# A recommendation tower on one core: a third streamed table, another order of the first phase, and a second layer with samples on partitions

## The chip, the cores and the metric

The kernel runs on 1 core of one Trainium2 chip. The metric is the device time of the program in microseconds (us). The runs are compared by their medians, and the profile is that of one further execution.

## The reference

There are 2048 samples, 39 tables and 39 ids per sample. Each looked-up row of 64 numbers is reduced to its sum, so a sample has 39 numbers; the products of all 741 pairs and 16 dense features go through a perceptron of three layers.

```python
e = jnp.stack([tbl_0[ids[:, 0]], ..., tbl_38[ids[:, 38]]], axis=1)   # 2048 x 39 x 64
s = jnp.sum(e, axis=-1)
z = s[:, _ROW] * s[:, _COL]                 # the 741 pairs i < j
h = jnp.concatenate([z, dense_ctx], axis=1)
h = jnp.maximum(h @ W_top1 + b_top1, 0.0)   # 757 x 512
h = jnp.maximum(h @ W_top2 + b_top2, 0.0)   # 512 x 256
y = h @ W_top3                              # 256 x 1
```

Of the 39 tables 29 have 1000 or 1250 rows, 7 have 12500 and 3 have 125000.

## The kernel before

**Samples.** 16 tiles of 128 samples; two tiles make a step (`STEPS = 8`, `TT = 2`), four a quad (`QUADS = 4`, 512 samples). Quad 2 is steps 4 and 5, quad 3 is steps 6 and 7.

**Three ways to a row's sum.** The ten tables over 1250 rows can be gathered: GpSimd issues one indirect DMA per tile and table (L482), 136 in all, into one of two slots of `rows`; VectorE reduces them (`row_sums`, L608). The 29 small tables are loaded whole, in nine groups (`NQ = 9`), one piece of 1 MB each (`load_piece`, L417). Their row sums make a table of 128 partitions (low part of the row number along the free axis, high part on partitions); TensorE does the sums of pieces 1 to 8 (`sum_on_tensor`, L975; `turn_sums`, L986; the copy between them is ScalarE's, L827), and VectorE splits and places them (L553 to L562). Last, up to four tables of 12500 rows are *streamed*: loaded whole in four strips each, two in use for quad 2 and four for quad 3 (`STREAMED = (0, 0, 2, 4)`), and looked up instead of gathered. VectorE sums three strips of each (`sum_strip`, L573), ScalarE the strip `SCALAR_STRIP = 1`, a row at a time (L834); `split_stream` (L582, L584) makes the table.

**A look-up** of one group (or streamed table) for one quad is a *unit*: `select_inputs` (TensorE, L955) gives `a`, ScalarE's Relu makes `onehot` (L790), `select` (TensorE, two matmuls, L964) picks the sums by the first digit, `keep` (VectorE, L602) masks with the second digit in `low_spread` or `high_spread`, and `collect` (TensorE, L995) adds over partitions into `looked_ps`, 32 partitions for each quad. The result is copied (L795), turned back (`turn_first` L1003, `turn_rest` L1012, `turn_back` L1021) and placed into `s` (L801).

**The first phase** (`turns`, 36 of them) does all small groups: four quads of each of groups 0 to 5, then quad 0 of groups 6, 7, 8 (turns 24, 25, 26; `FIRST_DONE` is 26), then their other quads. A group's collects are issued together (`batches`), two turns after its last unit; turns 24, 25 and 26 are each a batch of their own. `turn_first` stands at turn 30. ScalarE's turns 28 to 33 also make the rounded W1 (`w1_high`, L806), VectorE makes its remainders (`w1_low`, L743), two of them in turns 30 and 31, one after the second `zt_low`, three after the third, and then that of W2 (L778).

**The steps.** In step g TensorE multiplies the first layer of samples g (L1054; products are made of three matmuls, high by high, high by low, low by high), transposes z of step g+1 (L1030, after VectorE's `pairs`, L639), multiplies the second layer into `h2_ps`, starts the first layer of g+1 (`head`), and multiplies with W3 (L1190). ScalarE makes the rounded parts (L844, L856), the Relu of the second layer (L895) and the copy of y (L913); VectorE the remainders (L647, L662). Step 2 has two units between its matmuls, step 4 has four (`ask`, `look`). The last step (7) is done by rows, with samples on partitions: L1087, with `last_y` (L674, L677, L682) on VectorE.

**Order in a step.** All orders are written out by hand. VectorE in step g (0 to 3): first strip of table g, row sums of step g+1 tile 0, kept, h1_low, row sums tile 1, kept, pairs, h1_low, three `zt_low`, the other two strips of table g, split of table g. ScalarE: a quarter of the rows of its strip ahead of `h1_high`, two more quarters behind it, the last quarter behind y. A strip's load on SP (L466) waits until the strip six places before it in `strips` has been summed (`PIECE_SLOTS = 6`); the first six wait for the pieces, W1 and W2 that lie there.

**Queues at the start.** SP: ids, coefficients, `low_ids`, piece 0, constants, piece 1; then it waits for `low_written` (low_dram is written from ScalarE's queue, L919) and issues the nine spreads (L433) with the other pieces between them.

Of the kernel before, what the change touches and what calls it, by code (L numbers as in the profile page):

```python
# [31 lines left out]
P = 128  # L32
B = 2048
T = B // P
# [8 lines left out]
K1 = 6  # L43
# [18 lines left out]


# [11 lines left out]
STREAM_LOW = P  # L75
STREAM_ROWS = -(-12500 // STREAM_LOW)

STREAMED = (0, 0, 2, 4)
X = max(STREAMED)

STRIPS = ((0, 25), (25, 50), (50, 74), (74, STREAM_ROWS))
# [64 lines left out]

VECTOR_STRIPS = {g: [(g, k) for k in range(len(STRIPS)) if k != SCALAR_STRIP] for g in range(X)}
SCALAR_STRIPS = {g: [g] for g in range(X)}
TABLES_IN_STEP = {g: [g] for g in range(X)}


def build(nc, ids, ids_T, dense, tables, small_rows, stream_rows, coef, const, w1, w2, b2, w3, rows_of_2, out):
# [8 lines left out]
    with ExitStack() as ctx:  # L161
# [86 lines left out]
        back_rest = looked_ps[:, 0:QT * AHEAD * LANES].rearrange("p (k h f) -> p k h f", k=QT, f=LANES)  # L248
        back_ps = looked_ps[:, 0:QT * LANES].rearrange("p (k f) -> p k f", f=LANES)
# [62 lines left out]
        last_h2_done, last_h2_steps = sem("last_h2_done"), sem("last_h2_steps")  # L312
        h2_done, h2_made, y_done, y_made = sem("h2_done"), sem("h2_made"), sem("y_done"), sem("y_made")
# [57 lines left out]
        W1_HIGH_TURN = 28  # L371
        W1_TURNS = range(30, 32)
# [7 lines left out]
        vector_strips = [strip for g in VECTOR_STRIPS for strip in VECTOR_STRIPS[g]]  # L380
        scalar_tables = [i for g in SCALAR_STRIPS for i in SCALAR_STRIPS[g]]
# [5 lines left out]
        def strip_use(strip):  # L387

            slot = strip_slot(strip)
            before = sum(n % PIECE_SLOTS == slot for n in range(NQ))  # L390
            return 16 * (before + strips.index(strip) // PIECE_SLOTS + 1)

# [3 lines left out]
        def _(sp):  # L396
# [73 lines left out]
            sp.wait_ge(y_made, STEPS - 1 + TT)  # L470
# [31 lines left out]
        def _(dve):  # L502
# [181 lines left out]

            def step(g):
# [7 lines left out]

                mine = VECTOR_STRIPS[g] if g in VECTOR_STRIPS else []

                def strips_of(first, last):
                    for strip in mine[first:last]:
                        sum_strip(strip)

                late = g + 2 == STEPS  # L700
                if late:
# [10 lines left out]
                    zt_low_of(1)  # L712
                    for t in range(TT):
                        last_h1_low(t)
                        if t > 0:
                            dve.wait_ge(rows_of_2_in, 16)
# [56 lines left out]
            w1_low(len(W1_TURNS))  # L773
            zt_low(0, "first", 2)
            for c in range(len(W1_TURNS) + 1, K1):
                w1_low(c)
# [7 lines left out]
        def _(act):  # L784
# [7 lines left out]
            def copy_looked(first, last, count):  # L792

                act.wait_ge(collected, count)
                nc.scalar.activation(looked_T[first:last, :], looked_ps[first:last, :], ACT.Copy).then_inc(  # L795
                    looked_copied, 1)
# [62 lines left out]
            def step(g):  # L859
                nxt = 1 - g % 2  # L860
                found = len(STEP_UNITS[g]) if g in STEP_UNITS else 0
                strip_rows = [(i, row) for i in (SCALAR_STRIPS[g] if g in SCALAR_STRIPS else [])
                              for row in range(SCALAR_ROWS)]
# [9 lines left out]
                late = g + 2 == STEPS  # L873
                hots(0, 1)
# [17 lines left out]
                act.wait_ge(h2_done, g + 1)  # L892
                for m in range(M2):
                    from_ = sel_ps[:, 0:NB] if late and m else h2_ps[:, m * NB:(m + 1) * NB]
                    nc.scalar.activation(h2[:, m, :], from_, ACT.Relu,  # L895
                                         bias=b2_sb[:, m:m + 1]).then_inc(h2_made, 1)
# [15 lines left out]
                act.wait_ge(y_done, g + 1)  # L912
                nc.scalar.activation(y[:, g * TT:(g + 1) * TT], h2_ps[:, 0:TT], ACT.Copy).then_inc(y_made, 1)  # L913
# [37 lines left out]
        def _(pe):  # L951
# [38 lines left out]
            def collect(n, group, first, last):  # L990
# [4 lines left out]
                nc.tensor.matmul(looked_ps[group * LANES:(group + 1) * LANES, :],  # L995
                                 const_sb[0:count, start:start + LANES], kept[0:count, n % KEPT_RING, :],
                                 start=first, stop=last).then_inc(collected, 1)

            def turn_first():

                pe.wait_ge(looked_copied, 1)
                for k in range(QT):
                    last = nc.tensor.transpose(back_first[:, k, :], looked_T[0:LANES, k * P:(k + 1) * P],  # L1003
                                               ident[0:LANES, 0:LANES])
                last.then_inc(back_done, 1)

            def turn_rest():

                lanes = LANES * AHEAD
                pe.wait_ge(looked_copied, 2)  # L1010
# [5 lines left out]
            def turn_back(g):  # L1016

                lanes = LANES * min(len(STEP_UNITS[g]), QT)
                pe.wait_ge(looked_copied, 3 + with_units.index(g))
# [93 lines left out]
            def step(g):  # L1113
# [41 lines left out]
                if not late:  # L1155
# [3 lines left out]
                    transpose_z(g + 1, nxt, 1, nxt)  # L1159
                pe.wait_ge(w2_split, 1)  # L1160
                pe.wait_ge(h1_lo_made, 2 * g + 1)
                second_layer(0, 0)
                if late:
                    second_layer(1, 0, late)
                    transpose_z_of(0)
                pe.wait_ge(h1_lo_made, 2 * (g + 1))
                second_layer(0, 1)
                if not late:
                    transpose_z(g + 1, nxt, 2, nxt)
                    second_layer(1, 0)  # L1170
                collect_step()
                second_layer(1, 1, late)
# [4 lines left out]
                if late:  # L1177
# [6 lines left out]
                    pe.wait_ge(h2_made, M2 * (STEPS - 1))  # L1184
                    last_second_layer(0)
                    last_turn(1)
                pe.wait_ge(h2_made, M2 * (g + 1))
                for t in range(TT):
                    for m in range(M2):
                        last = nc.tensor.matmul(h2_ps[:, t:t + 1], h2[:, m, t * P:(t + 1) * P],  # L1190
                                                w3_sb[:, m:m + 1], start=(m == 0), stop=(m == M2 - 1))
                last.then_inc(y_done, 1)
# [18 lines left out]
            for n, (q, h) in enumerate(turns):  # L1211
# [32 lines left out]
                if n - 2 in batches:  # L1244
                    pe.wait_ge(kept_made, n - 1)
                    for m in batches[n - 2]:
                        collect(m, turns[m][1], turns[m][0] == 0, turns[m][0] == NQ - 1)
# [115 lines left out]
```

## Time and profile before

| | us |
|---|---|
| median of 3 runs (lowest, highest) | 206.38 (206.19, 206.89) |
| the profiled execution | 205.23 |
| its span, first to last instruction | 203.4 |
| TensorE busy | 181.4 |
| GpSimd busy | 134.9 |
| VectorE busy | 123.5 |
| ScalarE busy | 97.0 |

The busy times are of the span. Matmuls are pipelined and their ends are modelled, so TensorE's share is read together with the gaps in its timeline. An idle time in a row stands in square brackets ahead of the instruction that ended it, with what released it.

### The profile page before, as it was taken

What the parts mean: (1) busy time and instruction counts of PE and PEld (TensorE: products, weight loads), DVE (VectorE), ACT (ScalarE), POOL (GpSimd) and SP (SyncE); (2) the same over time, 40 slices, a digit from 0 to 9 for tenths busy, and PEclk for the clock granted to TensorE, in tenths of its full rate; (3) what the DMA queues carried; (4) which work ended last, traced back from release to release, by engine and by line L of the source; (5) the groups of instructions that cost most, each with busy time, mean ns of one, the idle gap of its engine ahead of it and who ended that gap; (6) DMA issues with size and microseconds to landing.
All of it is one profiled execution on the core that took longest, in us unless ns stands there. A gap on an engine that the chain in (4) does not pass through costs nothing.

```text
span 203.4 us, 3433 instructions
## 1 busy us (share of the span) xinstructions
PE 181.4 (89%) x1238; PEld 141.7 (70%) x1238; DVE 123.5 (61%) x203; ACT 97.0 (48%) x348; POOL 134.9 (66%) x144
## 2 busy tenths in 40 slices
PE   0859899999999757999799999989969999999993
PEld 0733254444425337999799879989857999999882
DVE  2275557774648977568968965878567146046225
ACT  3554255444469361757748745946414314123330
POOL 3777777777777877877877777777778777720000
PEclk9999999999999997999999999999999999999999
DMA  5968999999991147912963961711111111100000
GB/s 157 307 217 276 342 338 391 387 335 349 263 367 49 26 119 246 331 35 60 407 246 85 411 218 29 234 25 26 29 26 19 29 26 26 29 13 0 0 3 2
DMA packets 12358, 32.94 MB, mean 162 GB/s; under 512 B 3374, under 2 KB 4758, under 8 KB 11190
## 3 DMA queue, kind: packets, MB, share of 16 engines
q1 hardware_dynamic: 7846, 28.20, 40.1%
q0 software_dynamic: 4352, 4.47, 9.7%
q8 instruction: 10, 0.16, 0.3%
q10 hardware_dynamic: 144, 0.07, 0.1%
q14 instruction: 6, 0.05, 0.1%
HBM read 32.64 MB, written 0.08 MB: 161 GB/s over the span
## 4 chain that ended last, share of the span: by engine, by line
POOL 53%; PE 22%; issue 17%; DMA 3%; DVE 3%; ACT 0%; DVEq 0%
POOL rows L482 53%; PE h_ps L1054 12%; PE h_ps L1087 4%; DMA ids_sb<-in_ids 2%; PE zt_ps L1030 1%; DMA rows<-in_tbl,ids_sb 1%; PE h_ps L1190 1%; PE zt_ps L1087 1%; DVE z L639 1%; DVE kept L602 1%; PE sel_ps L1087 1%; PE sel_ps L1054 1%; PE looked_ps L995 0%; PE looked_ps L1104 0%; PE zt_ps L1044 0%
## 5 line engine op out<-in xcount | busy, mean ns | idle before, releaser
L482 POOL DMA_INDIRECT rows<-in_tbl,ids_sb x136 | 134.1, 986 | 43.7 <-issue 41.1
L1054 PE MATMUL h_ps<-zt_hi,w_hi 128*128 128x256 f32 x168 | 48.0, 286 | 3.0 <-DVE w_lo L743 3.0
L1054 PE MATMUL h_ps<-zt_lo,w_hi 128*128 128x256 f32 x168 | 47.5, 283 | 0.0
L1054 PE MATMUL h_ps<-zt_hi,w_lo 128*128 128x256 f32 x168 | 47.4, 282 | 0.0
L1054 PEld LDWEIGHTS h_ps<-zt_hi,w_hi 128*128 128x128 f32 x168 | 32.3, 192 | 4.5 <-DVE w_lo L743 4.1
L1054 PEld LDWEIGHTS h_ps<-zt_lo,w_hi 128*128 128x128 f32 x168 | 32.4, 193 | 0.3
L1054 PEld LDWEIGHTS h_ps<-zt_hi,w_lo 128*128 128x128 f32 x168 | 32.2, 192 | 0.0
L602 DVE SCALAR_TENSOR_TENSOR kept<-low_spread,const_sb,h_ps 96x512 f32<-96x512 uint8 (+1 forms) x24 | 17.7, 743 | 10.8 <-PE h_ps L964 10.8
L834 ACT ACTIVATE piece<-piece 128x64 f32<-128x64 f32 x100 | 24.0, 245 | 0.0
L662 DVE SCALAR_TENSOR_TENSOR h_lo<-h_ps,h_hi 128x512 fp32r<-128x512 f32 x14 | 9.6, 688 | 21.5 <-ACT h_hi L856 21.5
L790 ACT ACTIVATE onehot<-a_ps 128x512 fp32r<-128x512 f32 x24 | 14.3, 594 | 14.6 <-PE a_ps L955 14.1
L573 DVE TENSOR_REDUCE strip_sums<-piece 128x24 f32<-128x1536 f32 (+1 forms) x12 | 20.8, 1765 | 0.0
L856 ACT ACTIVATE h_hi<-h_ps 128x512 fp32r<-128x512 f32 x14 | 8.3, 596 | 25.7 <-PE h_ps L1054 25.7
L834 ACT ACTIVATION_READ_ACCUMULATOR piece<-piece 128x1 f32 x100 | 19.1, 191 | 0.0
L647 DVE TENSOR_TENSOR zt_lo<-zt_ps,zt_hi 128x512 fp32r<-128x512 f32 x20 | 13.1, 685 | 7.4 <-ACT zt_hi L844 7.3
L844 ACT ACTIVATE zt_hi<-zt_ps 128x512 fp32r<-128x512 f32 x20 | 11.2, 597 | 12.3 <-PE zt_ps L1030 12.3
L964 PE MATMUL h_ps<-onehot,table 128*96 128x512 f32 (+1 forms) x48 | 15.6, 407 | 0.5 <-DVE table L562 0.5
L1054 PE MATMUL h_ps<-h_hi,w_hi 128*128 128x256 f32 x52 | 16.0, 307 | 0.0
L995 PE MATMUL looked_ps<-kept,const_sb 96*32 96x512 f32 (+2 forms) x84 | 14.8, 603 | 0.5 <-DVE kept L602 0.5
L639 DVE TENSOR_TENSOR z<-s 128x741 f32<-128x741 f32 (+2 forms) x18 | 14.6, 843 | 0.3
L1054 PE MATMUL h_ps<-h_hi,w_lo 128*128 128x256 f32 x52 | 14.5, 278 | 0.0
L1054 PE MATMUL h_ps<-h_lo,w_hi 128*128 128x256 f32 x52 | 14.4, 278 | 0.0
(125 smaller groups left out, 295.9 us busy)
## 6 DMA issues: line engine op xcount, KB each, us to landing
piece<-in_small SPq DMA_DIRECT2D x9, 1024.0 KB, 14.2
piece<-in_stream SPq DMA_DIRECT2D x8, 800.0 KB, 8.0
piece<-in_stream SPq DMA_DIRECT2D x8, 768.0 KB, 7.1
rows<-in_tbl,ids_sb POOLq DMA_INDIRECT x136, 2.4
piece<-in_w SPq DMA_DIRECT2D x2, 768.0 KB, 18.5
low_spread<-low_dram SPq DMA_DIRECT2D x6, 192.0 KB, 6.2
low_spread<-low_dram SPq DMA_DIRECT2D x3, 256.0 KB, 17.9
piece<-in_w SPq DMA_DIRECT2D x1, 512.0 KB
```

The source lines that it names most:

```text
L482: nc.gpsimd.indirect_dma_start(out=rows[:, slot, t, f * D:(f + 1) * D], out_offset=None, in_=tables[f], in_offset=bass.IndirectOffsetOnAxi ...
L573: nc.vector.tensor_reduce(strip_sums[:, i, first:last], piece[:, slot, 0:(last - first) * D].rearrange("p (r d) -> p r d", d=D), axis=AX.X ...
L602: nc.vector.scalar_tensor_tensor(out=kept[0:count, n % KEPT_RING, :], in0=spread, scalar=const_sb[0:count, own:own + 1], in1=bank_[0:count ...
L639: nc.vector.tensor_tensor(z[:, slot, t:t + 1, first * NF:last * NF].rearrange("p t (d i) -> p t d i", i=NF), s[:, now, 0:NF].unsqueeze(2). ...
L647: nc.vector.tensor_tensor(zt_lo[:, part], zt_banks[banks, c][:, :], zt_hi[:, part].bitcast(f32), ALU.subtract).then_inc(zt_lo_made, 1)
L790: nc.scalar.activation(onehot[:, n % HOT_RING, :], bank_[:, :], ACT.Relu).then_inc(onehot_made, 1)
L834: nc.scalar.activation(there, there, ACT.Copy, accum_out=strip_sums[:, i, first + row:first + row + 1]).then_inc(strip_row_summed, 1)
L844: nc.scalar.activation(zt_hi[:, 2 * c * NB:2 * (c + 1) * NB], zt_banks[banks, c][:, :], ACT.Copy).then_inc(zt_hi_made, 1)
L964: last = nc.tensor.matmul(bank_[0:count, :], part, onehot[:, n % HOT_RING, :], start=(half == 0), stop=(half == 1))
L995: nc.tensor.matmul(looked_ps[group * LANES:(group + 1) * LANES, :], const_sb[0:count, start:start + LANES], kept[0:count, n % KEPT_RING, : ...
L1054: last = nc.tensor.matmul(out_ap, lhs[a][:, k, m * P:(m + 1) * P], rhs[b][:, k * NB:(k + 1) * NB], start=(k == 0 and (a, b) == terms[0]), ...
L1087: last = nc.tensor.matmul(out_ap, lhs[a][:, k * NB + t * P:k * NB + (t + 1) * P], rhs[b][:, k, :], start=(k == 0 and (a, b) == terms[0]), ...
```

## The change

- Quad 2 gets a third streamed table (`STREAMED = (0, 0, 3, 4)`): its two steps gather seven tables for each tile instead of eight, and step 2 has three units.
- The strips are cut at 26, 46, 72 instead of 25, 50, 74: ScalarE's has 20 rows instead of 25, VectorE's have 26. Strips and splits are spread over steps 0 to 3 by written lists, with places at the beginning, middle and end of a step. ScalarE's rows too: 24 in each of steps 0 to 2, 8 in step 3.
- Pieces 1 to 3 are queued on SP ahead of the wait for `low_written`; spreads 0 and 1 are issued from ScalarE's queue, in its turn 2; SP issues the others, a piece between them.
- The collects of turns 24, 25, 26 are issued together in turn 28, to three column groups of another bank (`first_rest_ps`), and `turn_first` adds the four groups by a matmul with `fold` over 128 partitions. ScalarE copies both banks first.
- `w1_high` in turns 24 to 29, `w1_low` in turns 26 to 31, none after.
- Steps 4, 5 and 6 do the second layer by rows (`second_rows`): the halves of `h2_ps` are tiles of samples, VectorE adds b2, and applies Relu and W3 in the step after (`rows_out`), ScalarE sums over the row by an accumulating copy (VectorE for step 6). The matmuls with W3, the Relu on ScalarE and the copy of y stay for steps 0 to 3.

```diff
-STREAMED = (0, 0, 2, 4)
+STREAMED = (0, 0, 3, 4)
-STRIPS = ((0, 25), (25, 50), (50, 74), (74, STREAM_ROWS))
+STRIPS = ((0, 26), (26, 46), (46, 72), (72, STREAM_ROWS))
-VECTOR_STRIPS = {g: [(g, k) for k in range(len(STRIPS)) if k != SCALAR_STRIP] for g in range(X)}
-SCALAR_STRIPS = {g: [g] for g in range(X)}
-TABLES_IN_STEP = {g: [g] for g in range(X)}
+VECTOR_STRIPS = {0: ([(0, 0), (0, 2)], [(0, 3)], [(1, 0), (1, 2)]),
+                 1: ([(1, 3)], [], [(2, 0), (2, 2)]),
+                 2: ([(2, 3)], [], [(3, 0), (3, 2)]),
+                 3: ([(3, 3)], [], [])}
+SCALAR_STRIPS = {0: [(0, 0, 20), (1, 0, 4)], 1: [(1, 4, 20), (2, 0, 8)], 2: [(2, 8, 20), (3, 0, 12)],
+                 3: [(3, 12, 20)]}
+SPLITS = {1: ([0], [], [1]), 2: ([], [2], []), 3: ([], [], [3])}
...
-            parts = [numbers] if q < LAST else [numbers[:1], numbers[1:]]
-            for part in parts:
-                batches[part[-1]] = part
+            part = numbers if q < LAST else numbers[1:]
+            batches[part[-1]] = part
+        batches[FIRST_DONE] = [FIRST_DONE - 2, FIRST_DONE - 1, FIRST_DONE]
-        W1_HIGH_TURN = 28
-        W1_TURNS = range(30, 32)
+        W1_HIGH_TURN = 24
+        W1_TURNS = range(26, 32)
...
-            load_piece(1)
+            for n in range(1, PIECES_FIRST):
+                load_piece(n)
             sp.wait_ge(low_written, 16)
-            for q in range(NQ):
-                sp.dma_start(low_spread[0:unit_rows(q), q, :],
-                             low_dram[START[q]:START[q] + WIDTH[q], :].unsqueeze(0).broadcast_to(
-                                 (SMALL_LOW, WIDTH[q], T * P))).then_inc(low_in[q], 16)
-                if 1 <= q and q + 1 < NQ:
-                    load_piece(q + 1)
+            for q in range(SPREADS_FIRST, NQ):
+                sp.dma_start(low_spread[0:unit_rows(q), q, :], spread_of(q)).then_inc(low_in[q], 16)
+                if PIECES_FIRST <= q + 2 < NQ:
+                    load_piece(q + 2)
...
+            def rows_out(g, reduce=False):
+                dve.wait_ge(h2_done, g + 1)
+                before = TT * (g - ROWS_FROM)
+                if g == ROWS_FROM:
+                    dve.wait_ge(rows_of_2_in, 16)
+                if before:
+                    dve.wait_ge(y_made, ROWS_FROM + before)
+                for t in range(TT):
+                    from_ = sel_ps[:, 0:N2] if g + 2 == STEPS and t else h2_ps[:, t * N2:(t + 1) * N2]
+                    nc.vector.tensor_tensor(h2[:, t, :], from_, b2_w3_rows[:, 0, :], ALU.add).then_inc(rows_added, 1)
+                for t in range(TT):
+                    dve.wait_ge(rows_added, before + t + 1)
+                    nc.vector.scalar_tensor_tensor(out=h2[:, t, :], in0=h2[:, t, :], scalar=0.0,
+                                                   in1=b2_w3_rows[:, 1, :], op0=ALU.max,
+                                                   op1=ALU.mult).then_inc(rows_scaled, 1)
...
+                if g > ROWS_FROM:
+                    rows_out(g - 1)
...
-                strips_of(0, 1)
+                sum_strips(begin)
...
                 h1_low(g, 0)
+                sum_strips(middle)
...
+                split_tables(split_middle)
                 kept_of(1, 2)
                 double(g + 1)
                 pairs(g + 1, nxt, 0)
+                split_tables(split_pairs)
                 kept_of(2, 3)
...
-                strips_of(1, len(mine))
-                if g in TABLES_IN_STEP:
-                    for i in TABLES_IN_STEP[g]:
-                        split_stream(i)
+                sum_strips(end)
+                split_tables(split_end)
...
                 if n == 2:
                     coefs(COEF_FIRST, NU)
+                    act.wait_ge(low_written, 16)
+                    for q in range(SPREADS_FIRST):
+                        nc.scalar.dma_start(low_spread[0:unit_rows(q), q, :], spread_of(q)).then_inc(low_in[q], 16)
...
                 if n == FIRST_DONE + 4:
+                    copy_looked(0, P, FIRST_DONE + 1, first_rest_ps)
+                    act.wait_ge(looked_copied, 1)
                     copy_looked(0, LANES, FIRST_DONE + 1)
...
-                    last = nc.tensor.transpose(back_first[:, k, :], looked_T[0:LANES, k * P:(k + 1) * P],
-                                               ident[0:LANES, 0:LANES])
+                    last = nc.tensor.matmul(back_first[:, k, :], looked_T[:, k * P:(k + 1) * P], fold,
+                                            start=True, stop=True)
...
+            def second_rows(t, half, apart=False):
+                to = sel_ps[:, 0:N2] if apart and t else h2_ps[:, t * N2:(t + 1) * N2]
+                last = by_rows(to, (h1_hi, h1_lo), (w2_hi, w2_lo), M1, range(2 * half, 2 * half + 2), t)
+                if t == TT - 1 and half:
+                    last.then_inc(h2_done, 1)
```

## Rows read from the trace of the kernel before

**Rows 1.** The page: busy time by engine; chain that ended last, by engine.
```profile
PE 181.4 (89%) x1238; PEld 141.7 (70%) x1238; DVE 123.5 (61%) x203; ACT 97.0 (48%) x348; POOL 134.9 (66%) x144
...
POOL 53%; PE 22%; issue 17%; DMA 3%; DVE 3%; ACT 0%; DVEq 0%
```

**Rows 2.** The chain of waits in order of time: start us, us, what.
```profile
28.02 0.94 POOL rows L482
...
146.71 2.47 DMA rows<-in_tbl,ids_sb
...
149.81 0.74 DVE kept L602
...
160.56 0.87 PE h_ps L1190 x8
...
174.16 0.96 PE h_ps L1190 x8
```

**Rows 3.** TensorE's timeline: start us, us, instruction, [idle before, releaser].
```profile
21.97 1.07 PE L975 MATMUL zt_ps<-piece,const_sb 128*32 128x512 f32 x8 [0.66 <-DMA piece<-in_small]
...
77.42 0.38 PE L1054 MATMUL h_ps<-zt_hi,w_hi 128*128 128x256 f32 x1 [2.22 <-DVE w_lo L743]
...
86.48 1.03 PE L1030 MATMUL zt_ps<-ident,z 128*128 128x128 f32 x8
...
101.33 1.09 PE L1030 MATMUL zt_ps<-ident,z 128*128 128x128 f32 x8 [1.27 <-DVE z L639]
...
117.23 1.09 PE L1030 MATMUL zt_ps<-ident,z 128*128 128x128 f32 x8
...
134.00 1.10 PE L1030 MATMUL zt_ps<-ident,z 128*128 128x128 f32 x8 [0.77 <-DVE z L639]
...
150.69 0.68 PE L964 MATMUL sel_ps<-onehot,stream_table 128*98 128x512 f32 x2 [1.80 <-DVE kept L602]
```

**Rows 4.** Timelines of ScalarE's queue, VectorE and SP's queue, 6 to 35 us.
```profile
6.53 0.34 ACTq L919 DMA_DIRECT2D low_dram<-kept  x1
...
10.11 2.35 DVE L540 TENSOR_REDUCE sums<-piece 128x16 f32<-128x1024 f32 x2 [3.76 <-DMA piece<-in_small]
...
14.68 1.28 SPq L433 DMA_DIRECT2D low_spread<-low_dram  x2
...
17.69 0.74 DVE L602 SCALAR_TENSOR_TENSOR kept<-low_spread,const_sb,sel_ps 96x512 f32<-96x512 uint8 x1 [3.48 <-DMA low_spread<-low_dram]
...
34.55 0.82 DVE L608 TENSOR_REDUCE s<-rows 128x10 f32<-128x640 f32 x1 [0.21 <-DMA rows<-in_tbl,ids_sb]
```

**Rows 5.** TensorE's timeline, collects of four units and of one.
```profile
35.84 1.06 PE L995 MATMUL looked_ps<-kept,const_sb 96*32 96x512 f32 x8
...
41.56 1.07 PE L995 MATMUL looked_ps<-kept,const_sb 96*32 96x512 f32 x8
...
56.19 1.04 PE L995 MATMUL looked_ps<-kept,const_sb 128*32 128x512 f32 x2
```

**Rows 6.** Loads of strips (L466) issued from 93 to 100 us.
```profile
DMA to landing us min/median/max: 4.4/5.2/6.0
```

**Rows 7.** Timelines of VectorE, ScalarE and GpSimd, 74 to 186 us.
```profile
74.87 0.69 DVE L647 TENSOR_TENSOR zt_lo<-h_ps,zt_hi 128x512 fp32r<-128x512 f32 x1 [1.49 <-ACT zt_hi L844]
...
90.73 3.40 DVE L573 TENSOR_REDUCE strip_sums<-piece 128x24 f32<-128x1536 f32 x2
...
92.84 0.17 ACT L913 ACTIVATE y<-h_ps 128x2 f32<-128x2 f32 x1 [1.14 <-PE h_ps L1190]
...
165.38 0.69 DVE L662 SCALAR_TENSOR_TENSOR h_lo<-h_ps,h_hi 128x512 fp32r<-128x512 f32 x1 [6.81 <-ACT h_hi L856]
...
178.41 0.95 POOL L482 DMA_INDIRECT rows<-in_tbl,ids_sb  x1 [0.30 <-issue]
...
185.41 0.60 DVE L608 TENSOR_REDUCE s<-rows 128x5 f32<-128x320 f32 x2
```

**Rows 8.** Stretch of 1 us: PE, PEld, DVE, ACT, POOL busy; granted clock; DMA; GB/s.
```profile
79.00:80.00 1.00, 1.00 (x7) 1.00 (x7) 1.00 (x1) 0.00 (x0) 0.69 (x2) 0.50 0.79 314
```

More of the change, by code:

```diff
@@ L61 @@
 PIECE_SLOTS = 6
+PIECES_FIRST = 4
+SPREADS_FIRST = 2
 ON_TENSOR = tuple(range(1, 9))
@@ L379, in build @@
         strips = [(i, k) for i in range(X) for k in range(len(STRIPS))]
-        vector_strips = [strip for g in VECTOR_STRIPS for strip in VECTOR_STRIPS[g]]
-        scalar_tables = [i for g in SCALAR_STRIPS for i in SCALAR_STRIPS[g]]
+        vector_strips = [strip for g in VECTOR_STRIPS for part in VECTOR_STRIPS[g] for strip in part]
+        scalar_tables = list(range(X))
         SCALAR_ROWS = STRIPS[SCALAR_STRIP][1] - STRIPS[SCALAR_STRIP][0]
@@ L391, in strip_use, with spread_of @@
             return 16 * (before + strips.index(strip) // PIECE_SLOTS + 1)
+        def spread_of(q):
+            return low_dram[START[q]:START[q] + WIDTH[q], :].unsqueeze(0).broadcast_to((SMALL_LOW, WIDTH[q], T * P))
         block = ctx.enter_context(nc.Block())
@@ L692, in kept_of, with sum_strips, split_tables @@
                         keep(unit_of_step[g] + j, sel_ps)
-                mine = VECTOR_STRIPS[g] if g in VECTOR_STRIPS else []
-                def strips_of(first, last):
-                    for strip in mine[first:last]:
+                begin, middle, end = VECTOR_STRIPS[g] if g in VECTOR_STRIPS else ([], [], [])
+                split_middle, split_pairs, split_end = SPLITS[g] if g in SPLITS else ([], [], [])
+                def sum_strips(which):
+                    for strip in which:
                         sum_strip(strip)
+                def split_tables(which):
+                    for i in which:
+                        split_stream(i)
                 late = g + 2 == STEPS
+                if g > ROWS_FROM:
+                    rows_out(g - 1)
                 if late:
@@ L861, in step @@
                 found = len(STEP_UNITS[g]) if g in STEP_UNITS else 0
-                strip_rows = [(i, row) for i in (SCALAR_STRIPS[g] if g in SCALAR_STRIPS else [])
-                              for row in range(SCALAR_ROWS)]
+                strip_rows = [(i, row) for i, first, last in (SCALAR_STRIPS[g] if g in SCALAR_STRIPS else [])
+                              for row in range(first, last)]
                 def hots(first, last):
@@ L873, in step @@
                 late = g + 2 == STEPS
+                if g > ROWS_FROM:
+                    for t in range(TT):
+                        at = (g - 1) * TT + t
+                        act.wait_ge(rows_scaled, at + 1 - ROWS_FROM * TT)
+                        nc.scalar.activation(h2[:, t, :], h2[:, t, :], ACT.Copy,
+                                             accum_out=y[:, at:at + 1]).then_inc(y_made, 1)
                 hots(0, 1)
@@ L891, in step @@
                     copy_looked(0, LANES * min(found, QT), unit_of_step[g] + found)
[L892 to L896, printed above, removed]
+                if g < ROWS_FROM:
+                    act.wait_ge(h2_done, g + 1)
+                    for m in range(M2):
+                        nc.scalar.activation(h2[:, m, :], h2_ps[:, m * NB:(m + 1) * NB], ACT.Relu,
+                                             bias=b2_sb[:, m:m + 1]).then_inc(h2_made, 1)
                 if found:
@@ L988, in turn_sums, with collect @@
                 last.then_inc(sums_turned, 1)
-            def collect(n, group, first, last):
+            def collect(n, group, first, last, to=looked_ps):
                 u, _ = units[n]
@@ L1183, in step @@
                     last_first_layer(1, range(3, K1))
-                    pe.wait_ge(h2_made, M2 * (STEPS - 1))
+                    pe.wait_ge(rows_added, TT * (STEPS - 1 - ROWS_FROM))
                     last_second_layer(0)
                     last_turn(1)
[L1187 to L1192, printed above, removed]
+                if g < ROWS_FROM:
+                    pe.wait_ge(h2_made, M2 * (g + 1))
+                    for t in range(TT):
+                        for m in range(M2):
+                            last = nc.tensor.matmul(h2_ps[:, t:t + 1], h2[:, m, t * P:(t + 1) * P],
+                                                    w3_sb[:, m:m + 1], start=(m == 0), stop=(m == M2 - 1))
+                    last.then_inc(y_done, 1)
                 if late:
@@ L1246, in _ @@
                     for m in batches[n - 2]:
-                        collect(m, turns[m][1], turns[m][0] == 0, turns[m][0] == NQ - 1)
+                        collect_turn(m)
             pe.wait_ge(onehot_made, len(turns))
@@ L1253, in _ @@
                     for m in batches[last]:
-                        collect(m, turns[m][1], turns[m][0] == 0, turns[m][0] == NQ - 1)
+                        collect_turn(m)
             pe.wait_ge(w1_split, W1_HALF)
```

51 lines of the change are left out of this document (33 added, 18 removed).

## Prediction

> **How the profile is read, and what bounds the kernel.** First the page: TensorE is busy in 89% of the span, but the chain that ended last lies on GpSimd for 53% and on TensorE for 22% [rows 1]. Both are true, of different parts. Next the chain in order of time: the gathers follow each other every 1.25 us up to the one issued at 146.71, its data land 2.47 us later, VectorE resumes at 149.81, and from 153 us on the chain is almost all TensorE [rows 2]. Last, TensorE's own timeline, read for its idle time [rows 3]: 0.66 us at 21.97 (a piece), 2.22 at 77.42 (the low part of W1), 1.27 at 101.33 and 0.77 at 134.00 (z late from VectorE), 1.80 at 150.69 (a kept that stands behind row sums, which wait for the gather). Elsewhere TensorE is back to back. So the end is set by TensorE's queue: what is taken from it between 22 and 195 us counts, work on another engine counts only where it makes one of these waits, and GpSimd counts only at 150 us. The end of the gathers is no bound yet: the last is issued at 178.41 and used at 185.41, after the 2.47 us of a landing some 4 us of slack [rows 2, 7].
>
> I walk through the change in the order of time. Signs are changes of the end.
>
> **1. Start: pieces 1 to 3 are queued before the spreads, spreads 0 and 1 go from ScalarE's queue.** Now SP issues the first spread at 14.68, the first kept starts on it at 17.69, 3.0 us later, on quiet DMA engines [rows 4]. TensorE's piece sum at 21.97 follows that kept by 4.28 us, 0.66 of them waiting for piece 2 [rows 3, 4]. After that every round of four turns repeats in 5.72 us (the collects at 35.84 and 41.56 [rows 5]), so a shift here goes to the end. Sooner pieces remove the 0.66. But pieces 1 to 3 are 3 MB behind a piece that lands at 10.1 us [rows 4], and at the 340 GB/s or so that the page has for the loaded stretch behind it they keep the engines full to about 20 us, just when the first spread is wanted. What does load do to another queue's transfer? The twentieth gather is issued at 28.02 to 28.96 under load, and VectorE gets its rows at 34.55: 5.6 us, against 2.47 quiet, so +3.1 [rows 2, 4]. The write of low_dram, issued at 6.53, released SP only at 14.68 [rows 4]. I take low_dram 0.6 us later (15.3), and a landing 5.9 us after: 21.2. That is 3.5 later, less 0.66: **+2.9**. Bounds: -0.7 (no load felt) and +4.2 (write 1.6 later, full 3.1, and a share of bandwidth). Behind the waiting ScalarE stand onehot 3 and the first copy of sums; both have until about 18 us, so a second or two there costs nothing.
>
> The Trainium skill ("Trainium Kernel Development and Optimization", Key Constraints) says that transfers from SP, ScalarE and GpSimd run on the same 16 engines and interleave, and that issuing from several saves issue time only. It speaks against a private lane for the spreads; the late gather agrees. With a private lane this term would be -0.7, by the rule some plus.
>
> **2. Joint collects and W1 sooner.** A collect costs TensorE the same 1.04 us with two instructions as with eight (1.07) [rows 5]. Three turns (24 to 26) each had their own; together they cost one: -2.0 at most. Against it: the first turn back becomes eight instructions over 128 rows instead of four over 32 (about +0.5), it waits for two ScalarE copies in a row instead of one (+0.6, partly hidden), and VectorE has six W1 subtractions of 0.7 in turns 26 to 31 where it had two. These turns then go at VectorE's pace, some 1.3 us, and the last turns already do. I take -1.3 for the last kept (bounds 0 and -2.0). After it, TensorE waited until 77.42 for the fourth to sixth W1 piece. Without these it waits for zt_lo, which VectorE starts at 74.87 and ends at 75.56 [rows 7]: -1.8. Together **-3.1**, bounds -1.8 and -4.0. W1's loads are queued ahead of the strips and sooner than now, so I see no wait for them in ScalarE's turns 24 to 29.
>
> **3. Step 0.** Now the granted clock is 0.50 of full speed in a stretch from 79 us, after the idle time at 77.42 [rows 8]; that is the 1.2 GHz level, and it costs some 1.8 us. A shorter gap may save the clock, but not time: VectorE now sums three strips before z of step 1 (three times 1.84, scaled from 1.74 for 24 rows), and z is ready about 9.25 us after the step's start where it was used 9.06 after it (86.48) [rows 3]. **+0.2**.
>
> **4. Step 1: the wait that I expect to decide.** Strip (1,3) is now summed at the start of step 1, ahead of the row sums. Its slot is that of (0,1), ScalarE's strip. ScalarE sums rows 18 and 19 of that strip only after its y copy of step 0, at 92.84 [rows 7]. So the slot is free at 93.5, SP issues, and a strip takes at least 4.4 us to land [rows 6]: 98.0. VectorE, with (1,0) and (1,2) from 90.73, is there at 94.4 [rows 7]. It waits 3.6 us, sums to 99.85, and then has what took it 4.2 us from its row sums at 97.12 to z at 101.33, and the split of table 0 (0.6): 104.6. Behind the waiting VectorE are row sums, h1_low, z, and TensorE for z. **+3.3**, of which I take 3.2; bounds +1 (landing in 2 us) and +4. TensorE's gap becomes 4.5 us. Gaps of 2.2 us at 77.42 were followed by the half clock, gaps of 1.8 us at 150.69 were not. I take a half-clock stretch like the first: **+1.4**, bounds 0 and +1.8.
>
> The Trainium skill ("TensorE: Matmul & The Clock Gate", Part 1) says that the gate passes all pulses or half of them, by how busy the array has lately been. The row at 79 us agrees. If the gate ignored this gap, the term would be 0.
>
> **5. Third streamed table.** Four gathers go, 5.0 us of GpSimd. Step 2 gets a third look: inputs, two selects (0.8 us of TensorE; the collect is shared), a kept (0.7) and a split (0.5) on VectorE between the two halves of z, and the look waits for the split. By VectorE's order z of step 3 (now 117.23 [rows 3]) moves by split 0.5, select 0.6 and kept 0.65: **+1.7**, bounds +0.8 (TensorE's work alone) and +2.4. In step 3 VectorE has one strip fewer to do around the split and no 2.9 us wait for ScalarE: the gap at 134.00 goes, **-0.8**. In step 4 the gather lands 5.0 us sooner, at 144.2, ahead of where VectorE asks (3.0 us before the row sum at 149.2, behind which the kept of 149.81 stands), so the 1.80 goes, and some 0.2 of the next wait, for z: **-2.0**. If the kernel were over 2 us earlier there, the gather would bind again.
>
> **6. Second layer by rows, steps 4 to 6.** Same matmuls in number and size. The product with W3 goes: 0.87 in step 4, 0.96 in step 5 [rows 2]; that of step 6 lies in the wait for the last h1_low and gives nothing. **-1.8**. The adds, scalings and reductions fall on VectorE where it idles 6.81 us in step 5 [rows 7], as long in step 6 and some 3 us in the tail; at about 0.42 each (two per step and kind) they are hidden. ScalarE swaps two Relus for two accumulating copies, early in the step, before its 3 us wait. Without that cover this would cost up to 2 us.
>
> **Sum:** 2.9 - 3.1 + 0.2 + 3.2 + 1.4 + 1.7 - 0.8 - 2.0 - 1.8 = +1.7. Span 203.4 to 205.1; the profiled execution 205.23 to 206.9; it stands 1.15 under the median of the runs, 206.38, so the forecast is 208.1.
>
> **Rivals.**
> A. *The forecast*: both new waits, 208.1 (its own range 207.0 to 209.5). Chance 0.30.
> B. *The start is not delayed*: the first spread lands at 17.7 to 19 because the small packets pass. For it: low_dram's packets were served while piece 1 ran. Against: the late gather. Term 1 is -0.7: 204.5. It decides from a landing before 19.5, where the sum turns negative. Chance 0.20.
> C. *Strip (1,3) is no wait*: ScalarE's rows or the landing come sooner than I read, the terms of 4 fall: 203.5. Against: the order of ScalarE's code and 4.4 us. 0.10.
> D. *Both B and C*: 199.9. The gathers allow it, their slack is 4 + 5.0 us. 0.10.
> E. *The clock holds through the long gap*: 206.7, no change to tell. 0.15, with what else ends there.
> F. *Worse*: the start waits too and its gap of over 4 us also brings the half clock (+1.5), or the spread lands at the bound: 210.5. 0.15.
>
> Within 0.3% (0.6 us) is about what a measurement of this kernel can tell from no change. Faster: B, C, D, 0.40. Same: E, 0.15. Slower: A, F, 0.45. The range, 201.0 to 211.0, leaves out most of D and the tail of F. The single likeliest value is A's.
>
> **What the profile after will show.** The first kept near 21 us (B: 18). The last kept of the first phase moves by term 1, less 1.3. No wait for w_lo. In step 1 VectorE idle some 3.6 us ahead of its fourth strip, released by a DMA, and TensorE idle 4.5 us ahead of z, with a granted clock of 0.5 behind it. z of step 3 some 17.6 us behind z of step 2 (15.9 now), and 19 with the half clock. No wait over 1 us at the look of step 4. 132 gathers. Steps 5 and 6 shorter by 0.9 each. Most likely to make me wrong: load that the spreads do not feel, or a clock that holds.

## The result: slower, by more than forecast

The changed kernel takes 212.18 us in the median of 4 runs (209.20 to 212.41), the kernel before 206.28 beside it (204.82 to 206.89): a ratio of 1.023, 95% interval 1.016 to 1.030, so it is slower, clear of the noise. Two of the four, 212.41 and the profiled 212.39, count as slow runs (over 1.5% above the fastest) and are left out of the ratio; the others, 209.20 and 211.97, have a mean of 210.6, and that of 211.97 has the same mean granted clock as the profiled one, 0.943. The profiled execution's span is 210.6, which is 7.2 more than the 203.4 of before. The direction was the forecast's; the size was not: the sum gave +1.7 us and 208.1. The median of the four lies 1.2 us above the upper end of the range, 211.0, the mean of those two 0.4 below it.

The page of the changed kernel answers to [rows 1]: busy time by engine, the chain by engine, then the granted clock in 40 slices of 5.3 us.

```profile
PE 182.3 (87%) x1223; PEld 143.3 (68%) x1223; DVE 129.4 (61%) x218; ACT 92.3 (44%) x309; POOL 131.4 (62%) x140
...
PEclk9976758999999999999985999999999999999999
...
PE 71%; DMA 12%; DVE 11%; issue 3%; ACT 2%; DVEq 0%
```

GpSimd has left the chain (53% before): the gathers set nothing now. TensorE's clock is at half from about 13 to 20, 23 to 34 and 109 to 116 us. Before, only the stretch near 80 us was slow [rows 8].

Now the chain of the changed kernel, in order of time (start, us, what):

```profile
6.53 9.12 DMA low_dram<-kept
15.67 8.61 DMA low_spread<-low_dram
24.30 0.03 DVE kept L619
```

The write of low_dram takes 9.1 us, and the first spread 8.6 us from issue to landing; in the kernel before it took 3.0 [rows 4]. The same in the timelines, ScalarE's queue first, then VectorE, then TensorE's next lookup:

```profile
15.67 1.55 ACTq L980 DMA_DIRECT2D low_spread<-low_dram  x2
```

```profile
24.30 0.74 DVE L619 SCALAR_TENSOR_TENSOR kept<-low_spread,const_sb,sel_ps 96x512 f32<-96x512 uint8 x1 [10.01 <-DMA low_spread<-low_dram]
```

```profile
25.10 1.17 PE L1020 MATMUL sel_ps<-onehot,table 128*96 128x512 f32 x2 [4.69 <-DVE kept L619]
```

The first kept is 6.6 us later than at 17.69. TensorE's timeline from the first layer on, to be laid beside [rows 3]:

```profile
82.94 0.36 PE L1119 MATMUL h_ps<-zt_hi,w_hi 128*128 128x256 f32 x1 [1.32 <-DVE zt_lo L664]
...
91.91 1.09 PE L1095 MATMUL zt_ps<-ident,z 128*128 128x128 f32 x8 [1.31 <-DVE z L656]
...
109.70 1.97 PE L1095 MATMUL zt_ps<-ident,z 128*128 128x128 f32 x8 [3.92 <-DVE z L656]
...
129.75 1.10 PE L1095 MATMUL zt_ps<-ident,z 128*128 128x128 f32 x8 [0.73 <-DVE z L656]
...
145.35 1.04 PE L1095 MATMUL zt_ps<-ident,z 128*128 128x128 f32 x8
...
162.29 1.09 PE L1095 MATMUL zt_ps<-ident,z 128*128 128x128 f32 x8
...
177.00 1.03 PE L1095 MATMUL zt_ps<-ident,z 128*128 128x128 f32 x8
```

These rows, each less the matching one of before, give the shift at each step: +5.5 at 82.94, +5.4, +8.4, +12.5, +11.4, +9.1, +8.2, and +7.2 for the transposes of the last step. The 3.92 us gap answers to VectorE's wait for strip (1, 3). Its slot is freed by ScalarE's rows of strip (0, 1), the last two of which stand behind the copy of y. ScalarE's copy of y, SP's load behind it, and VectorE's wait:

```profile
98.29 0.17 ACT L964 ACTIVATE y<-h_ps 128x2 f32<-128x2 f32 x1 [1.14 <-PE h_ps L1263]
```

```profile
98.96 0.33 SPq L483 DMA_DIRECT2D piece<-in_stream  x1
```

```profile
103.39 1.89 DVE L590 TENSOR_REDUCE strip_sums<-piece 128x26 f32<-128x1664 f32 x1 [3.59 <-DMA piece<-in_stream]
```

and behind it stands the slow clock (columns as in [rows 8]):

```profile
110.00:112.00 2.00, 2.00 (x11) 2.00 (x10) 0.76 (x2) 0.90 (x2) 1.40 (x2) 0.50 1.01 399
```

### The profile page after: what moved, and what is told of

It reads as the page before. It is cut to its first block, busy times and chain, and to the rows that moved or that the text cites. A ratio compares the mean times of both kernels' runs of the same rounds, so it can differ in the third digit from the quotient of the medians.

```text
span 210.6 us, 3383 instructions
## 1 busy us (share of the span) xinstructions
PE 182.3 (87%) x1223; PEld 143.3 (68%) x1223; DVE 129.4 (61%) x218; ACT 92.3 (44%) x309; POOL 131.4 (62%) x140
## 4 chain that ended last, share of the span: by engine, by line
PE 71%; DMA 12%; DVE 11%; issue 3%; ACT 2%; DVEq 0%
PE h_ps L1119 26%; PE h_ps L1158 7%; PE looked_ps L1051 5%; PE zt_ps L1095 5%; PE h_ps L1020 5%; DMA low_dram<-kept 4%; DMA low_spread<-low_dram 4%; PE zt_ps L1031 4%; PE sel_ps L1020 4%; PE a_ps L1011 3%; DVE z L656 3%; DVE strip_sums L590 2%; PE h_ps L1011 2%; DMA piece<-in_stream 2%; PE zt_ps L1042 2%
## 5 line engine op out<-in xcount | busy, mean ns | idle before, releaser
L499 POOL DMA_INDIRECT rows<-in_tbl,ids_sb x132 | 130.5, 989 | 43.4 <-issue 39.3
L1119 PEld LDWEIGHTS h_ps<-zt_lo,w_hi 128*128 128x128 f32 x168 | 31.5, 188 | 0.3
L590 DVE TENSOR_REDUCE strip_sums<-piece 128x26 f32<-128x1664 f32 x12 | 22.1, 1877 | 3.6 <-DMA piece<-in_stream 3.6
L878 ACT ACTIVATE piece<-piece 128x64 f32<-128x64 f32 x80 | 19.2, 247 | 2.8 <-DMA piece<-in_stream 2.8
L1095 PE MATMUL zt_ps<-ident,z 128*128 128x128 f32 x80 | 12.4, 297 | 7.2 <-DVE z L656 6.0
L619 DVE SCALAR_TENSOR_TENSOR kept<-low_spread,const_sb,sel_ps 96x512 f32<-96x512 uint8 (+1 forms) x12 | 8.9, 740 | 15.0 <-DMA low_spread<-low_dram 10.0
L1020 PE MATMUL h_ps<-onehot,table 128*96 128x512 f32 (+1 forms) x48 | 17.0, 438 | 0.6 <-DVE table L579 0.6
L1095 PEld LDWEIGHTS zt_ps<-ident,z 128*128 128x128 f32 x80 | 9.9, 152 | 8.7 <-DVE z L656 7.1
L878 ACT ACTIVATION_READ_ACCUMULATOR piece<-piece 128x1 f32 x80 | 15.4, 192 | 0.0
L1020 PE MATMUL sel_ps<-onehot,table 128*96 128x512 f32 (+1 forms) x24 | 8.7, 446 | 7.5 <-DVE kept L619 4.7
```

What stands on the lines that cost most here:

```text
L499: nc.gpsimd.indirect_dma_start(out=rows[:, slot, t, f * D:(f + 1) * D], out_offset=None, in_=tables[f], in_offset=bass.IndirectOffsetOnAxi ...
L590: nc.vector.tensor_reduce(strip_sums[:, i, first:last], piece[:, slot, 0:(last - first) * D].rearrange("p (r d) -> p r d", d=D), axis=AX.X ...
L619: nc.vector.scalar_tensor_tensor(out=kept[0:count, n % KEPT_RING, :], in0=spread, scalar=const_sb[0:count, own:own + 1], in1=bank_[0:count ...
L878: nc.scalar.activation(there, there, ACT.Copy, accum_out=strip_sums[:, i, first + row:first + row + 1]).then_inc(strip_row_summed, 1)
L1020: last = nc.tensor.matmul(bank_[0:count, :], part, onehot[:, n % HOT_RING, :], start=(half == 0), stop=(half == 1))
L1095: last = nc.tensor.transpose(zt_banks[banks, c][:, (k * TT + t) * P:(k * TT + t + 1) * P], z[:, parity, t, (2 * c + k) * P:(2 * c + k + 1) ...
```

## The experiments

"Best" below is e5_both, the edits of e1_start and e4_strip together; E1 to E10 are the runs by number. Each ratio is taken to executions of the kernel before made beside that run, whose medians are 205.79 us (25 executions; e1, e2, e4, e5), 205.94 (7; e3, e6, e7, e8) and 205.85 (7; e9, e10), not to the 206.28 of the first line. Spans are those of one profiled execution each.

| run | median us (n) | ratio to before, 95% interval | span |
|---|---|---|---|
| before | 206.28 (4) | | 203.4 |
| changed | 212.18 (4) | 1.023 (1.016 to 1.030) | 210.6 |
| e1_start | 203.97 (10) | 0.993 (0.989 to 0.997) | 201.8 |
| e4_strip | 205.76 (10) | 1.001 (0.997 to 1.005) | 204.8 |
| e5_both (best) | 198.69 (4) | 0.967 (0.961 to 0.973) | 197.9 |
| e2_quiet | 204.36 (10) | 0.996 (0.991 to 1.000) | 202.4 |
| e3_one_queue | 210.13 (4) | 1.019 (1.012 to 1.026) | 208.9 |
| e6_newstart | 212.28 (4) | 1.028 (1.022 to 1.035) | 209.0 |
| e7_two_tables | 203.62 (4) | 0.988 (0.982 to 0.993) | 201.5 |
| e8_columns | 201.59 (4) | 0.976 (0.970 to 0.982) | 200.1 |
| e9_w1_late | 201.68 (4) | 0.980 (0.972 to 0.988) | 198.8 |
| e10_strip_end | 202.45 (4) | 0.984 (0.979 to 0.990) | 198.6 |

### The start put back

```
-            for n in range(1, PIECES_FIRST):
-                load_piece(n)
+            load_piece(1)
             sp.wait_ge(low_written, 16)
-            for q in range(SPREADS_FIRST, NQ):
+            for q in range(NQ):
...
-                if PIECES_FIRST <= q + 2 < NQ:
-                    load_piece(q + 2)
+                if 1 <= q and q + 1 < NQ:
+                    load_piece(q + 1)
```
and ScalarE's wait and two spreads at its turn 2 are gone.

> The changed kernel with the order of the start put back: one piece ahead of the wait for the digits, all six spreads on SP's queue, one piece behind each. Theory A (the load of pieces 1 to 3 is what holds the first spread back, 8.6 us from its issue against 3.0): the first kept is back near 17.7 us, the last near 70, the span shrinks by 7 to 9 us to about 202, a gain of the median to 203 to 205. Rival (the joint collects, the sooner W1 split or the half clock of the first 33 us cost that time, not the order of the transfers): the first kept comes back but the last kept stays above 75 us and the span above 207.

VectorE in this run:

```profile
18.26 0.74 DVE L618 SCALAR_TENSOR_TENSOR kept<-low_spread,const_sb,sel_ps 96x512 f32<-96x512 uint8 x1 [4.55 <-DMA low_spread<-low_dram]
...
70.24 0.74 DVE L618 SCALAR_TENSOR_TENSOR kept<-low_spread,const_sb,h_ps 96x512 f32<-96x512 uint8 x1 [0.17 <-PE h_ps L1016]
```

The first kept is 6.0 us sooner than in the changed kernel, the last 7.8 (there 78.07), the span 8.8. So the order of the start costs 6.0 us by the landing and 1.8 more in the turns, where the changed kernel has the granted clock at 0.50 from 24 to 32 us and this run has 1.00 throughout the turns. That the clock is the cause of the 1.8 is read from the two traces, not tested by itself. The other 1.0 falls in step 2, below. Theory A holds, the rival falls.

### Load or queue

E2 keeps the spreads on ScalarE's queue, but pieces 2 and 3, and all that SP issues behind them, wait until spread 0 has landed; E3 keeps the pieces first, but all spreads are on SP's queue behind them.

```
 e2:         load_piece(1)
             sp.wait_ge(low_in[0], 16)
             load_piece(2)
             load_piece(3)

 e3:         for n in range(1, PIECES_FIRST):
                 load_piece(n)
             sp.wait_ge(low_written, 16)
             for q in range(NQ):      # and no spread on ScalarE's queue
```

> The changed kernel with spreads 0 and 1 still issued from ScalarE's queue at its turn 2, but with pieces 2 and 3 requested by SP only when spread 0 has landed. Theory A (the load of the pieces delays the spread): the time from issue to landing of the first spread falls from 8.6 us to 3 to 4 us, the first kept comes at 18 to 20 us, and the span shrinks by 4 to 7 us. Rival (ScalarE's queue, its late turn or its own two transfers are slow by themselves): the first spread still lands at 23 us or later.

> The changed kernel with pieces 1 to 3 still requested first, but all spreads on SP's queue behind them. Theory A (what counts is the bytes in flight ahead of the spread): the first spread lands at 20 to 24 us, the first kept comes there too, and the span stays within 3 us of the changed kernel's 210.6. Rival (the second queue gets the small share, the one queue would be quick): the first kept at 18 to 19 us and the span at 203.

The chain of E2, then that of E3:

```profile
15.18 3.13 DMA low_spread<-low_dram
```

```profile
15.68 7.39 DMA low_spread<-low_dram
```

Same queue as in the changed kernel and no load: 3.1 us instead of 8.6. Other queue and the load: 7.4. So it is the load that counts, and the queue adds at most 1.2 us to it. E3's first kept comes at 23.10 and its span is 208.9, as theory A had it. The load is more than the pieces requested first: while spread 0 is on its way in the changed kernel, SP issues five more spreads and four more pieces from 15.67 to 21.2 us, and E2 holds these back too. No run separates the two.

```profile
15.67 0.65 SPq L452 DMA_DIRECT2D low_spread<-low_dram  x1
16.36 0.59 SPq L435 DMA_DIRECT2D piece<-in_small  x1
```

The windows of the DMA view show how (queue: packets, MB, share of the 16 engines). In the changed kernel, from 17 to 18 us, behind the spread's issue at 15.67, and from 22 to 23 us:

```profile
q1 hardware_dynamic: 45, 0.34, 87.2%
q0 software_dynamic: 21, 0.03, 8.8%
...
q1 hardware_dynamic: 32, 0.19, 74.6%
q10 hardware_dynamic: 31, 0.06, 24.1%
```

and in E2 from 17 to 18 us:

```profile
q10 hardware_dynamic: 147, 0.27, 70.4%
q0 software_dynamic: 32, 0.03, 13.5%
```

Under the load of SP's queue (q1), ScalarE's queue (q10) has no packet from 17 to 18 us, and from 19 us on some 30 a microsecond with a quarter of the engines' time; alone it moves 147. The Trainium skill ("DMA: Bandwidth & Descriptors", Queues, rings and completion order) says that each DMA engine takes turns between the queues that have work, a packet at a time. The stretch at 22 us, where the two queues move 32 and 31 packets, agrees with it; the stretch before 19 us does not show it. Why nearly nothing of q10 is served in those three microseconds no run here settles.

E2's span fell by 8.2 us, more than the 4 to 7 expected: pieces 2 and 3, requested at 18.32 us, cost TensorE one wait of 1.3 us at 23.26, where E1 has 0.95, and the last kept comes 0.4 us after E1's.

### The new start alone

The kernel before, with the changed kernel's start and nothing else.

> The kernel before with nothing but the start of the changed one: pieces 1 to 3 requested ahead of the wait for the digits, spreads 0 and 1 from ScalarE's queue at its turn 2. Theory A (the order of the start costs this by itself): first kept at 23 to 25 us instead of 17.7, last kept at 77 to 80 instead of 70.8, the span longer by 6 to 9 us, a median of 212 to 215. Rival (the loss needs the joint collects or the sooner W1 split beside it): the span longer by under 4 us.

The first kept comes at 24.00, the last at 78.18 (70.84 before), step 0 is shifted by 7.3 us. The end of the profiled execution moves by 5.6, a little under what I expected; the median, 212.28, is 6.3 above the runs beside it. Part of the shift is taken back: the wait for the gather at 150.69 [rows 3] is gone, since everything else is later. The start alone makes the kernel before as slow as the whole change does.

### The strip rows of step 0

```
+                    at = [0, 7, 14, 20, 24] if g == 0 else [len(strip_rows) * k // parts for k in range(parts + 1)]
+                    for i, row in strip_rows[at[part]:at[part + 1]]:
```

> The changed kernel with ScalarE's strip rows of step 0 shared out as 7, 7, 6 and 4 instead of 6 each, so that the 20 rows of strip (0, 1) are summed before the y copy and the slot for strip (1, 3) comes free sooner. Theory A (that wait and the half clock behind it cost step 1 its 2.9 us and step 2's start some 2): VectorE's idle time of 3.6 us at the strip sum near 103 us is gone, the gap of 3.9 us of TensorE at 109.7 falls under 1 us, no half clock at 110 to 115 us, and the span shrinks by 4 to 5.5 us. Rival 1 (the half clock has another cause): only 2.5 to 3 us. Rival 2 (another wait is as late, the two row sums moved ahead or VectorE's own order): under 1 us.

VectorE, then TensorE, then the clock:

```profile
96.41 5.46 DVE L590 TENSOR_REDUCE strip_sums<-piece 128x26 f32<-128x1664 f32 x3
```

```profile
106.48 1.09 PE L1096 MATMUL zt_ps<-ident,z 128*128 128x128 f32 x8 [0.42 <-DVE z L656]
...
123.99 1.09 PE L1096 MATMUL zt_ps<-ident,z 128*128 128x128 f32 x8 [0.74 <-DVE z L656]
```

```profile
110.00:112.00 2.00, 2.00 (x19) 1.93 (x18) 1.91 (x2) 0.90 (x3) 1.65 (x2) 1.00 1.01 404
```

The three strips are summed in one go. From z of step 1 to z of step 2 it is 14.3 us (changed kernel 17.8), from there to z of step 3 17.5 (20.05): 3.5 for the wait, 2.5 for the half clock. The span falls by 5.8, a little more than expected, since the half clock cost more than the 2 us allowed for it. The place of two rows in ScalarE's order cost 6 us, and moving them brings the changed kernel level with the one before.

### Both

> Both edits together: the start in its former order, and the strip rows of step 0 as 7, 7, 6 and 4. Theory A: the two gains add, less about 1 us that the last gather gives back since steps 4 and 5 then run close behind it: span 196 to 199 us, a median of 198 to 201, under the kernel before by 3 to 4 per cent. Rival (the gather of the rows sets the second half as soon as the first is fast): the span stays at 200 to 202 us with a wait of TensorE for z behind a gather in step 4 or 6, as before.

TensorE's timeline of this run:

```profile
76.36 0.36 PE L1116 MATMUL h_ps<-zt_hi,w_hi 128*128 128x256 f32 x1 [1.31 <-DVE zt_lo L663]
...
85.32 1.09 PE L1092 MATMUL zt_ps<-ident,z 128*128 128x128 f32 x8 [1.58 <-DVE z L655]
...
117.11 1.09 PE L1092 MATMUL zt_ps<-ident,z 128*128 128x128 f32 x8 [0.73 <-DVE z L655]
...
132.66 1.04 PE L1092 MATMUL zt_ps<-ident,z 128*128 128x128 f32 x8
...
149.65 1.09 PE L1092 MATMUL zt_ps<-ident,z 128*128 128x128 f32 x8
...
164.35 1.03 PE L1092 MATMUL zt_ps<-ident,z 128*128 128x128 f32 x8
```

3.3% faster than the kernel before, and the best version found. The gains of the two edits are 8.8 and 5.8 by the spans, both at once give 12.7; the missing 1.9 is not the gather, as I had expected, for no wait behind a gather is left. It is 1.25 us of step 0's start (this run has short half-clock stretches at 13 to 17 and 23 to 27 us, E1 has none) and 0.9 us that was counted twice: the half clock in step 2 cost 1.6 us in E1 and 2.5 in the changed kernel.

### The parts of the rest

Each of these takes one part back out of the best version.

```
 e7:  STREAMED = (0, 0, 2, 4)          # two tables for quad 2
 e8:  ROWS_FROM = 6                    # steps 4 and 5 by columns
 e9:  W1_HIGH_TURN = 28; W1_TURNS = range(30, 32); the other w1_low behind zt_low, as before
 e10: VECTOR_STRIPS = {0: ([(0, 0), (0, 2)], [], [(0, 3), (1, 0), (1, 2)]),
```

> Both edits of the best version so far (former start, strip rows 7, 7, 6, 4), and quad 2 streamed with two tables as before: 136 gathers instead of 132 and one look less in step 2. Theory A (the third table pays in the second half): step 2 is 1.5 to 1.7 us shorter, but VectorE waits for gathered rows in step 4 again and the transposes of step 5 start at 152 to 154 us instead of 149.65; the span comes to 200 to 202 us. Rival (gathers have enough lead, the third table costs more than it gives): the span falls to 196 to 197 us.

VectorE and TensorE in E7:

```profile
148.85 0.69 DVE L624 TENSOR_REDUCE s<-rows 128x8 f32<-128x512 f32 x1 [2.65 <-DMA rows<-in_tbl,ids_sb]
```

```profile
150.34 0.68 PE L1017 MATMUL sel_ps<-onehot,stream_table 128*98 128x512 f32 x2 [1.39 <-DVE kept L618]
...
152.81 1.09 PE L1092 MATMUL zt_ps<-ident,z 128*128 128x128 f32 x8
```

Step 2 is 1.7 us shorter, and step 4 waits for the gather as before: the row sum starts at 148.85 (149.20 before), which the gathers' own pace sets. E7 began step 0 2.8 us later than the best version, but that had shrunk to 1.6 by z of step 4 (134.22 against 132.66), and the wait opens it again. z of step 5 comes 3.2 us later, the end 3.6. The third table costs 1.7 and gives more than it costs once the rest is fast.

> The same best version, with the second layer of steps 4 and 5 by columns again (6 in place of 4 as the first step with samples on partitions). Theory A (the rows form spares TensorE the product with w3 and a wait): steps 4 and 5 each take 0.8 to 1.0 us more, the span 199.5 to 200. Rival (its gain is off the path): the span stays within 0.3 us of 197.9.

From z of step 5 to z of step 6 it is 15.55 us against 14.70, from there to the last step's transposes 15.18 against 13.78: 0.85 and 1.40, the second more than expected, and a span 2.2 longer. The rows form is worth 2 us or more here (the medians are 2.9 apart).

> The best version so far (former start, strip rows 7, 7, 6, 4) with W1 split as late as in the kernel before: high parts from turn 28, low parts at turns 30 and 31 and the rest behind the zt_lo of the first step. Theory A (the sooner split is what shortened the stretch from the last kept to the first layer): the two waits of TensorE for w_lo, 0.7 and 2.2 us, are back in place of the 1.3 us for zt_lo, and the span grows by 1.3 to 2.3 us from 197.9. Rival (the two splits ahead of it only fill VectorE among the turns, and the turns pay): the span is the same within 0.5 us.

The waits of 0.74 and 2.22 us for w_lo are back (at 71.91 and 75.89). From the last kept to z of step 1 it is 16.75 us, in the best version 13.83: the sooner split gives 2.9 there. But the last kept stands at 69.31; it is at 71.49 in the best version and 70.43 in E10, which has the same turns and no half clock in them, so the four more subtractions in the turns cost at least 1.1. That leaves 1.8 at most; the span, with the clock's share of the turns in it, says 0.9, less than the 1.3 I expected. The medians, 201.68 and 198.69, are 3.0 apart, so the size is known only roughly.

> The same best version, with VectorE's sum of strip (0, 3) moved from the middle of step 0 to its end, so that z of step 1 is formed 1.9 us sooner there. Theory A (VectorE is the bound through steps 0 and 1, its work only moves): TensorE's gap of 1.3 to 1.6 us for z at the end of step 0 goes, one of 1.5 to 2.3 us comes at the end of step 1 in place of 0.4, the span within 0.7 us of 197.9. Rival (the gap of step 0 stands by itself): the span falls by 1.0 to 1.5 us.

TensorE in E10, and the clock behind the gap:

```profile
98.74 1.09 PE L1092 MATMUL zt_ps<-ident,z 128*128 128x128 f32 x8 [2.03 <-DVE z L655]
```

```profile
100.00:102.00 2.00, 2.00 (x11) 2.00 (x11) 1.29 (x2) 0.52 (x2) 1.48 (x2) 0.50 1.00 409
```

The gap at z of step 1 went (82.80, no wait), and the one at the next z grew from 0.4 to 2.0: VectorE is the bound through these two steps and its work only moved (z of step 2 lies 23.4 us behind the first layer's wait, in the best version 23.2). One long gap is worse than two short ones, for a half-clock stretch follows it: step 2 takes 19.0 us instead of 17.5. The span, 198.6, is within the 0.7 us that I expected, but it is that of E10's quickest execution, 200.38 us with a mean granted clock of 0.991. Two others took 202.0 and 202.9 at 0.974 and 0.975, while E5's four took 198.26 to 199.74 at 0.981 to 1.000. So E10 costs more than its profile shows, and "the work only moved" holds for VectorE, not for the time.

## Where the prediction held and where it missed, step by step

1. **Start, +2.9 forecast: the term that failed.** Mechanism and place were right: the load delays the spread. The size was the sum's mistake. I took the excess of one late gather, 3.1 us [rows 2, 4], for the spread's; measured are 8.6 against 3.0, an excess of 5.6, and low_dram 1.0 late instead of 0.6. E6 prices the term at +7.3 by the start of step 0, and my upper bound, 4.2, was no bound: I had written myself that the engines stay full to about 20 us, and a transfer that is hardly served until then lands well after 20. Nor had I counted what SP issues behind the pieces while the spread is on its way. On top came a half clock at 24 to 32 us (1.8 us), which I had only as rival F.
2. **Collects and W1, -3.1:** held in sum. E1, which has no half clock in the turns, shows it: from the first kept to the last 51.98 us (53.15 before), from there to TensorE's wait in the first layer 4.87 (6.58), so -1.2 and -1.7 where -1.3 and -1.8 were forecast. E9's profile gives W1's part as -0.9 to -1.8 net; the joint collects were not tried alone.
3. **Step 0, +0.2:** measured -0.1. The half clock of [rows 8] went, VectorE's third strip took its place with a gap of 1.31.
4. **Strip (1, 3), +3.2:** measured +2.9, VectorE's wait 3.59 against 3.6 forecast, TensorE's gap 3.92 against 4.5; E4 shows the cause. **The half clock, +1.4:** it came, and cost 2.5 (E4), above my bound of 1.8; in E1 and E2, behind a gap of the same length, it cost 1.6.
5. **Third table, +1.7, -0.8, -2.0:** measured +1.6 (step 2 in E4, 17.5, against 15.9), -1.2, -2.25. E7 shows the wait that it takes away.
6. **Rows form, -1.8:** measured -0.9 and -1.0 between the steps; E8, from the faster schedule, 2.2.

The forecast's +1.7 and these deviations give the span's +7.2: step 0 began 5.5 us late where terms 1 and 2 said -0.2, 5.7 too little; the clock in step 2 another 1.1; the rest together -1.3. Of the rivals F, 210.5, was the nearest: both waits and both half clocks. The experiments make the others true: B (no late start) was put at 204.5, and E1 and E2 are at 203.97 and 204.36; D, where neither wait is, at 199.9, and E5 is at 198.69. C (no wait for the strip) was put at 203.5 and E4 is at 205.76, higher because the start's term stays in it and was too small.

The Trainium skill's rule on shared engines ("Trainium Kernel Development and Optimization", Key Constraints), which the prediction set against a private lane for the spreads, is borne out by E2 against the changed kernel: 3.1 and 8.6 us on one and the same queue.

## What to carry to other kernels

A small transfer on which everything waits should be issued before the bulk loads, or these held until it has landed; a second queue doesn't protect it. When a buffer is shared, look at which instruction frees it and what stands ahead of that instruction in its engine's order: here two of twenty short operations behind a copy cost 6 us. Price a long gap of TensorE with the half-clock stretch that may follow it (here 1.5 to 2.5 us in step 2, behind gaps of 2.0 us and more), and a part by what it is worth once the other waits are gone: the table, the rows form and the sooner W1 all paid, and the total was slower.

## What the runs showed beyond that

- Half clock after gaps in the steps: behind 2.03 (E10), 2.22 ([rows 3], E6, E9) and 3.9 to 4.2 us (changed kernel, E1, E2, E3) it fell to 0.50, behind gaps of 0.4 to 1.8 us it stayed at 1.00. The lookup stage does not go by that: gaps of 2.0 to 2.8 us near 13 us left it at 1.00 (before, E1, E2, E3, E6, E10). The wait for the late first kept came with a half-clock stretch of 6 us or more in each of the four runs that have it (changed kernel, E3, E4, E6). The price of the half clock in step 2 was between 1.5 (E10) and 2.5 us (changed kernel).
- In the lookup stage the same start gave different clocks from run to run: none at half in E1, short stretches in E5, and 14 to 30 us with one pause in E7, whose step 0 began 2.8 us later than E5's. What decides it stays open. So differences of a microsecond between two medians of 4 are read above from the stages, not from the medians.
